# Attention and feed-forward block: score groups of two heads in one row of slots

**Trace summary.** One profiled execution on the slowest core, in us unless ns is written; L12 is line 12 of the kernel. 1 busy time (PEld: TensorE's weight loads), 2 busy tenths in 40 slices (PEclk: granted clock), 3 DMA queues, 4 the chain that ended last, 5 costly groups with the idle time before them and its releaser, 6 DMA issues.

```text
span 346.8 us, 9162 instructions
## 1 busy us (share of the span) xinstructions
PE 314.8 (91%) x3248; PEld 175.2 (51%) x3248; DVE 280.8 (81%) x655; ACT 237.1 (68%) x515; POOL 108.0 (31%) x186
## 2 busy tenths in 40 slices
PE   5958989999999999999999999999999999997792
PEld 5734445455454546455554546454555555553331
DVE  4736668898989888899998898989889988988722
ACT  2413266876959687778778696968777786956771
POOL 2432221424333242324242432434232424300000
PEclk9875789999999999999999999999999999999987
DMA  4231303123231414132322313131413223130000
GB/s 117 70 89 38 93 3 104 44 76 89 59 108 42 109 41 115 27 106 59 81 82 59 107 45 105 51 116 35 113 35 97 69 79 86 42 107 4 19 3 31
DMA packets 28415, 23.88 MB, mean 69 GB/s; under 512 B 5698, under 2 KB 25170, under 8 KB 28370
## 3 DMA queue, kind: packets, MB, share of 16 engines
q1 hardware_dynamic: 28370, 23.29, 24.6%
HBM read 15.47 MB, written 7.34 MB: 66 GB/s over the span
## 4 chain that ended last, share of the span: by engine, by line
PE 52%; SPq 20%; DMA 10%; ACT 5%; issue 5%; DVE 4%; POOL 2%; POOLq 0%; ACTq 0%; DVEq 0%
PE st_bank L846 13%; PE ctx_bank L880 12%; SPq L360 9%; DMA q_rows<-max_rows 7%; PE work L901 6%; PE work L938 5%; SPq L365 5%; PE work L908 5%; PE work L894 4%; SPq L352 3%; DMA q_rows<-q_scratch 2%; ACT probs L502 2%; SPq L392 2%; POOL q_part L325 2%; PE s_bank L853 2%
## 5 line engine op out<-in xcount | busy, mean ns | idle before, releaser
L502 ACT ACTIVATE probs<-st_bank 128x512 f32<-128x512 f32 x248 | 148.4, 603 | 64.1 <-PE st_bank L846 61.2
L647 DVE TENSOR_REDUCE neg_max<-s_bank 128x2 f32<-128x512 f32 x248 | 168.3, 683 | 24.2 <-PE s_bank L853 21.9
L846 PE MATMUL st_bank<-q_rows,k_rows 51*128 51x256 bf16 x496 | 94.3, 274 | 12.8 <-DMA q_rows<-max_rows 4.4
L853 PE MATMUL s_bank<-k_rows,q_rows 48*128 48x256 f16 x496 | 96.6, 279 | 3.7 <-DMA q_rows<-q_scratch 3.7
L880 PE MATMUL ctx_bank<-probs,v_ext 128*32 128x256 f32 x1024 | 69.8, 391 | 1.2 <-ACT probs L502 1.2
L901 PE MATMUL work<-r_hi,w 128*128 128x256 f16 x256 | 61.5, 280 | 2.8 <-DVE r_lo L618 1.0
L846 PEld LDWEIGHTS st_bank<-q_rows,k_rows 51*128 51x128 f16 x496 | 29.0, 94 | 67.9 <-issue 33.7
L901 PE MATMUL work<-r_lo,w 128*128 128x256 f16 x256 | 61.1, 278 | 0.0
L491 ACT ACTIVATE r_hi<-work 128x512 f16<-128x512 f32 x64 | 38.5, 602 | 14.7 <-PE work L901 12.2
L618 DVE SCALAR_TENSOR_TENSOR r_lo<-work,r_hi 128x512 f16<-128x512 f32 x64 | 43.5, 680 | 4.0 <-ACT r_hi L491 4.0
L722 DVE STREAM_TRANSPOSE turned<-ctx_bank 128x256 f32<-128x256 f32 x64 | 28.6, 446 | 22.2 <-PE ctx_bank L880 21.1
(11 more groups left out here) (97 smaller groups left out, 394.5 us busy)
## 6 DMA issues: line engine op xcount, KB each, us to landing
k_rows<-k_scratch SPq DMA_DIRECT2D x64, 96.0 KB
q_rows<-q_scratch SPq DMA_DIRECT2D x64, 96.0 KB
q_scratch<-q_part SPq DMA_DIRECT2D x48, 64.0 KB, 2.0
xin<-x SPq DMA_DIRECT2D x16, 128.0 KB, 2.2
k_scratch<-k_part SPq DMA_DIRECT2D x32, 64.0 KB, 2.0
out<-outs SPq DMA_DIRECT2D x16, 128.0 KB, 1.8
q_rows<-max_rows SPq DMA_DIRECT2D x64, 6.0 KB
w_sb<-w SPq DMA_DIRECT2D x1, 256.0 KB, 2.7
```

What stands on the lines that cost most here:

```text
L502: nc.scalar.activation(probs[head // GROUP % 2][:, head % GROUP, :, :].rearrange("p k q -> p (k q)"), exp_banks(s)[t % len(exp_banks(s))][ ...
L647: nc.vector.tensor_reduce(out=neg_max[:, t // HALF, t % 2, t % HALF // 2, :], in_=max_banks(s)[t % len(max_banks(s))][:, :].rearrange("p ( ...
L846: return mm(banks[t % len(banks)][:, kt * SEQ:(kt + 1) * SEQ], k[:, kt * P:(kt + 1) * P], q, start=True, stop=True)
L853: return mm(banks[t % len(banks)][:, qt * SEQ:(qt + 1) * SEQ], q[:, qt * P:(qt + 1) * P], k, start=True, stop=True)
```

**Old kernel.**

- time, median of two runs: 349.05 us
- the profiled execution: its own time, its span: 348.57 us, 346.8 us
- busy, share of the span: TensorE / VectorE / ScalarE / GpSimd: 91% / 81% / 68% / 31%
- chain that ended last: TensorE / SyncE's queue / DMA / ScalarE / VectorE: 52% / 20% / 10% / 5% / 4%
- DMA, mean over the span: 69 GB/s, 28415 packets
- TensorE clock granted, mean: 0.955

**Reference program.**

```python
# x: 16 batches x 256 tokens x 128 channels, float32; 16 heads of 8 channels
xn = layernorm(x)                                   # no gain, no shift
q, k, v = (split_heads(xn @ w.T * s + b) for ...)   # ternary w
attn = softmax(q k^T / sqrt(8))                     # 256 x 256 for each head and batch
attention = merge_heads(attn @ v) @ w_o.T * s_o + b_o
h = relu(s0 * [xn, -xn] @ W0) * 2                   # W0, W1, W2 of +1 and -1
h = relu(s1 * h @ W1) * 2                           # 512 x 512
out = x + attention + s2 * h @ W2
```

**Patch.** The 16 slots of one head become 8 slots of a pair of heads. In a slot TensorE fills `max_pair` with four products (two heads, two halves of the tokens), VectorE reduces all 1024 columns at once; the same holds for `exp_pair` and ScalarE. Each of them is one tensor of two banks, where before there were two banks of 512 columns in turn. `probs` holds eight heads for each half, contexts come in two groups of eight heads. The parts of q go to DRAM in one store, those of k in another, and DRAM scratch is double. The four operations that cut the maxima move from VectorE to GpSimd. The transposed context is written to `ctxT` directly; scale and bias of v move to the copy of v and to the output bias (`bo_all`). All work is placed in one row of 128 slots, with its own slot for the feed-forward work of the first and the last two batches; work banks are four instead of three.

```diff
-PE_SLOT = {"xT": 0, "l2_0": 0, "l2_1": 1, "qk": 3, "max1": 3, "ctx3": 4, "l0a": 4, "l0b": 5, ...}
+EXP_LAG = 8
+PE_AT = {"maxT0": 5, "maxT1": 9, "o": 22, "q": -10, "l2": -1, "k": -9, "l1_3": -3, "l1_0": -7, "l0a": -10,
+         "ctx1": 16, "ctx0": 12, "v": 1, "l1_1": -5, "l1_2": -6, "xT": -13, "l0b": -9}
+ACT_AT = {"q_mid": -7, "q": -10, "max0": 5, "v": 1, "ffn": -1, "r1a": -5, "max1": 8, "xT": -13, "r0b": -9,
+          "r1b": -3, "r0a": -10, "k": -9}
+DVE_AT = {"r0a": -9, "meanvar": -20, "r1b": -2, "r1a": -4, "stats": -22, "turned1": 17, "r0b": -8, "outs": 22,
+          "back": 20, "rden": 19, "turned0": 13}
+POOL_AT = {"q_lo": -6, "k_lo": -8, "split0": 4, "split1": 7, "q_rest": -7, "xT_lo": -11, "norm": -18,
+           "xres": -12, "ctxn": 19, "y": 3}
+SP_AT = {"rows": -3, "max0": 7, "k_store": -5, "q_store": -4, "x": -24, "out": 24, "max1": 11}
+FFN_LATER = {0: -7, 1: -1, BATCH - 2: 16, BATCH - 1: 16}
+INPUT_LATER = {1: -22}
+def slot_of(table, work, b):
+    later = FFN_LATER if work in FFN_WORK else INPUT_LATER if work in INPUT_WORK else {}
+    return PAIRS * b + table[work] + later.get(b, 0)
...
-        probs = [sb(f"probs{n}", [P, GROUP, TT, SEQ], f32) for n in range(2)]
+        probs = [sb(f"probs{n}", [P, HALF, TT, SEQ], f32) for n in range(2)]
-        s_bank = [bank(f"s_bank{n}") for n in range(2)]
-        st_bank = [bank(f"st_bank{n}") for n in range(2)]
+        max_pair = ctx.enter_context(nc.psum_tensor("max_pair", [P, 4 * SEQ], f32))
+        exp_pair = ctx.enter_context(nc.psum_tensor("exp_pair", [P, 4 * SEQ], f32))
...
-                    for part, ready in ((0, q_hi_ready), (1, q_mid_ready), (2, q_lo_ready)):
-                        s.wait(sp, ready, 1, 0, 1)
-                        sp.dma_start(q_scratch[:, part], q_part[:, part, :]).then_inc(q_stored, 16)
+            eng.wait_ge(q_hi_ready, b + 1)
+            eng.wait_ge(q_mid_ready, b + 1)
+            eng.wait_ge(q_lo_ready, b + 1)
+            eng.dma_start(q_scratch[b % 2].rearrange("r d e t -> (d e) r t"), q_part[:, :, :]
+                          ).then_inc(q_stored[b % 2], 16)
...
+            def split_max(b, half):      # GpSimd
+                nc.gpsimd.tensor_copy(part[:, 0], full).then_inc(max_split_step, 1)
...
+            def exponentials(b, p):
+                act.wait_ge(exp_psum, PAIRS * b + p + 1)
...
+                nc.scalar.activation(
+                    probs[p // GROUP][:, first:first + 2, :, :].rearrange("p h k q -> p (h k q)"),
+                    exp_banks(b, p)[:, :], ACT.Exp, scale=EXP_SCALE).then_inc(probs_ready, 1)
...
+                nc.vector.tensor_reduce(out=neg_max[:, p // GROUP, :, p % GROUP, :],
+                                        in_=max_banks(b, p)[:, :].rearrange("p (x q k) -> p x q k", x=2, q=TT),
+                                        op=ALU.max, axis=AX.X, negate=True).then_inc(max_ready, 1)
...
+            def max_scores(b, p):
...
+                    pe.wait_ge(max_ready, PAIRS * b + p)
+                bank = max_banks(b, p)
+                for qt in range(TT):
+                    for par in range(2):
+                        q, k = (tile_rows(rows, b, 2 * p + par, ROWS) for rows in (q_rows, k_rows))
+                        last = mm(bank[:, (2 * par + qt) * SEQ:(2 * par + qt + 1) * SEQ], q[:, qt * P:(qt + 1) * P],
+                                  k, start=True, stop=True)
+                last.then_inc(max_psum, 1)
...
+            def exp_scores(b, p):
...
+                    at_least(pe, probs_ready, PAIRS * b + p)
...
+            for s in range(FIRST_SLOT, END_SLOT):
+                for b, p in pair_in(s):
+                    max_scores(b, p)
+                for b, p in pair_in(s - EXP_LAG):
+                    exp_scores(b, p)
+                for job, b in due(PE_AT, s):
...
```

More of the change, by code:

```diff
@@ L46 @@
 VC = 32
+TURN = 32
 EPS = 1e-5
@@ L73 @@
[L73 to L115, removed]
@@ new lines, with due, pair_in @@
+L1_BLOCKS = ("l1_0", "l1_1", "l1_2", "l1_3")
+BANK = {"l0a": 0, "l1_0": 0, "maxT0": 0, "maxT1": 1, "xT": 1, "o": 1, "l0b": 1, "v": 1, "k": 2, "l1_2": 2,
+        "l2": 3, "q": 3, "ctx0": 3, "ctx1": 3}
+def slot_of(table, work, b):
+    later = FFN_LATER if work in FFN_WORK else INPUT_LATER if work in INPUT_WORK else {}
+    return PAIRS * b + table[work] + later.get(b, 0)
+def due(table, s):
+    return [(work, b) for work in table for b in range(BATCH) if slot_of(table, work, b) == s]
+def pair_in(s):
+    return [divmod(s, PAIRS)] if 0 <= s < PAIRS * BATCH else []
@@ L124, in build, with at_least @@
+def at_least(eng, sem, v):
+    if v > 0:
+        eng.wait_ge(sem, v)
 def build(nc, x, w4, bqkv, bo, sc7, k0, k1, k2, out):
@@ L317, in rest_q, with part_rows @@
[L317 to L325, removed]
+        def part_rows(par, part):
+            first = par * TILE + part * DH * QPARTS
+            return slice(first, first + DH * QPARTS)
@@ new lines, in load_k @@
+        def load_k(eng, b):
+            eng.wait_ge(k_stored[b % 2], 16 * (b // 2 + 1))
+            at_least(eng, exp_psum, PAIRS * (b - 2))
+            for par, part in itertools.product(range(2), range(KPARTS)):
+                src = k_scratch[b % 2, part, par * DH:(par + 1) * DH].rearrange("d e t -> d (e t)")
+                eng.dma_start(k_rows[b % 3][part_rows(par, part), :],
+                              src.unsqueeze(1).to_broadcast([DH, QPARTS, COLS])).then_inc(rows_loaded[b % 3], 16)
@@ new lines, in _ @@
+            load_q(sp, 0)
+            sp.wait_ge(ones_ready, 3)
+            for n in range(3):
+                for par in range(2):
+                    sp.dma_start(k_rows[n][par * TILE + ROWS:par * TILE + MROWS, :],
+                                 ones[:, :].rearrange("r (x t) -> r x t", x=1).to_broadcast([QPARTS, HALF, SEQ])
+                                 ).then_inc(ones_loaded, 16)
+            for s in range(FIRST_SLOT, END_SLOT):
+                for job, b in due(SP_AT, s):
+                    if job == "max0":
+                        store_max(b, 0)
+                    elif job == "max1":
+                        store_max(b, 1)
+                    elif job == "q_store" and b > 0:
+                        store_q(sp, b)
+                    elif job == "k_store" and b > 0:
+                        store_k(sp, b)
+                    elif job == "rows" and b > 0:
+                        load_k(sp, b)
+                        load_q(sp, b)
+                    elif job == "x" and b > 1:
+                        load_x(b)
+                    elif job == "out":
+                        store_out(b)
@@ new lines, in _ @@
+            for n in range(2):
+                nc.gpsimd.memset(v_ext[n][:, :, :, :], 0.0).then_inc(v_zeroed, 1)
+            pool.wait_ge(v_zeroed, 2)
+            for n in range(2):
+                nc.gpsimd.memset(v_ext[n][:, :, :, DH:DH + 1], 1.0).then_inc(v_ones_ready, 1)
+            for s in range(FIRST_SLOT, END_SLOT):
+                for job, b in due(POOL_AT, s):
+                    if job == "split0":
+                        split_max(b, 0)
+                    elif job == "split1":
+                        split_max(b, 1)
+                    elif job == "ctxn":
+                        normalise_context(b)
+                    elif job == "xT_lo" and b > 0:
+                        split_xT(nc.gpsimd, pool, b)
+                    elif job == "k_lo" and b > 0:
+                        split_k(nc.gpsimd, pool, b)
+                    elif job == "q_rest" and b > 0:
+                        rest_q(nc.gpsimd, pool, b)
+                    elif job == "q_lo" and b > 0:
+                        split_q(nc.gpsimd, pool, b)
+                    elif job == "y":
+                        add_residual(b)
+                    elif job == "xres":
+                        add_bias(b)
+                    elif job == "norm" and b > 0:
+                        normalise(b)
@@ new lines, in _ @@
+            second_layer_weights(1)
+            load_k(act, 0)
+            for s in range(FIRST_SLOT, END_SLOT):
+                for b, p in pair_in(s - EXP_LAG):
+                    exponentials(b, p)
+                for job, b in due(ACT_AT, s):
+                    if job == "max0":
+                        copy_maxima(b, 0)
+                    elif job == "max1":
+                        copy_maxima(b, 1)
+                    elif job == "xT" and b > 0:
+                        copy_xT(b)
+                    elif job == "q" and b > 0:
+                        scale_q(b)
+                        cut_q_hi(b)
+                    elif job == "q_mid" and b > 0:
+                        cut_q_mid(b)
+                    elif job == "k" and b > 0:
+                        scale_k(b)
+                        cut_k_hi(b)
+                    elif job == "r0a":
+                        relu0(b, 0)
+                    elif job == "r0b":
+                        relu0(b, 1)
+                    elif job == "r1a":
+                        relu1(b, 0)
```

(145 more changed lines are left out.)

898 lines of the change are left out of this document (368 added, 530 removed).

**Estimate beforehand.** It took TensorE to bound the steady part. From 349 us it subtracted 8 for the steady batches, 4 for the start, 10 for feed-forward filling the end and 4 for a shorter drain: 323 us, range 309 to 341.

**Outcome.** Change in run time: -9.5%.

The kernel takes 312.67 us after the change (median of 11 runs, 310.96 to 314.82), against 348.26 us before on the same chips (median of 10 runs, 343.31 to 353.19). The ratio is 0.905, with a 95% interval of 0.900 to 0.910: 36 us less. The profiled execution took 312.64 us, its span is 310.8 us.

A forecast was written before the change was run, and what follows sets the result against it.

The forecast's parts named there:

- TensorE is the bound in the steady part: Steady part of the kernel before: TensorE busy 19.51 of 20 us, VectorE 18.07, ScalarE 15.09, so TensorE bounds it.
- A batch takes 17.7 us before: Steady part before: batch of 16 reductions put at about 17.7 us, from 35 reductions in 40 us of records.
- Each border costs 0.1 us, half the groups save 1 to 1.5 us per batch: TensorE's switches into and out of score groups: 0.1 us lost each; 16 groups to 8 saves 1 to 1.5 us per batch.
- Only the borders count on TensorE; none of VectorE's and ScalarE's savings is on its path: Steady part: VectorE's 1.2 and ScalarE's 1.6 us less per batch are off TensorE's path; there only switches count.
- Single banks cost 0.5 us of stalls per batch: Score banks now single: TensorE may fill them only after the last reduction ends; 0.5 us of stalls charged.
- The start gains 4 us, the end 14: First reduction from 22.94 to about 19 us: 4 us; end: feed-forward filling it, about 10, and shorter drain, 4.

**Why the prediction was right in its total and wrong in its parts.**

The time fell from 348.26 to 312.67 us; 323 us was forecast, with a range of 309 to 341. The main cause is the steady stretch: a batch takes 16.54 us where it took 18.91, about 38 us over 16 batches. TensorE is the full engine before and after, and the score groups on it got 1.8 us shorter per batch. Of that, 0.8 us is borders: the score matmuls stand in 8 blocks between full-width work, not in 12, and a pair of borders costs 0.20 us. The other 1.0 us is waits for a free bank or for loaded rows, about 1.3 us per batch before and 0.3 after. Longer context bursts give 0.3 us more. These shares are counted in the two traces.

Two runs show what the gain needs. When the two score groups of each slot were taken apart again, with not one instruction more, the batch took 19.14 us and the kernel 353.56 us: TensorE's order can take back all of it. When VectorE got its old load of maxima back and nothing else changed, the batch took 17.69 us and VectorE was busy 19.23 of 20 us: without a lighter VectorE about half of the gain per batch is lost. Which part of the change removed the waits was not shown by a run of its own. The wide instructions, the new places of the jobs (no slot is left without one) and the fewer stores to DRAM came together.

Point by point:

- *TensorE is the bound in the steady part.* Right. Moving the cuts of the maxima off VectorE in the old kernel lowered VectorE's busy time by 1.5 us in 20 and brought only 1 to 4 us.
- *A batch takes 17.7 us before.* Wrong: 18.91. The prediction counted 35 reductions in 40 us and raised that by 256/248 for missing records. But none is missing: the other 8 of the 256 are the first batch's, which read `st_bank` and stand in a group of their own. And 40 us hold 33.8 reductions on average; this window happened to catch 35. The distance between two records of one operation, twelve batches apart, needs no such count.
- *Each border costs 0.1 us, half the groups save 1 to 1.5 us per batch.* The cost is right, 0.20 us for a pair of borders; the number is not. Four of the 16 slots had no other work on TensorE, so 12 blocks became 8, which saves 0.8 us per batch. Contexts of eight heads in one burst (1.86 us between neighbours, where one of four heads takes 1.00) add about 0.3, which the prediction had not counted in the steady part.
- *Only the borders count on TensorE; none of VectorE's and ScalarE's savings is on its path.* This is the step that failed, and it is why 0.5 us per batch was forecast and 2.37 measured. The prediction put TensorE's waits in the kernel before at nothing. They were about 1.3 us per batch, and 0.3 after. Some of them ended with a reduction (in slot 3, where two score groups followed each other directly, 0.15 us after it in every batch), some with an exponential, some with a DMA. For the old kernel VectorE's share in this was small: its cuts taken away alone brought 1 to 4 us. For the new one it was not: once TensorE needs 16.5 us, VectorE's old load does not fit, and with that load back alone the batch took 1.15 us more. A second engine close behind the first has to be judged against the new period, not the old one.
- *Single banks cost 0.5 us of stalls per batch.* Too much: the chain of reduction and refill runs in every slot, but the waits of TensorE in the batch at 155 to 172 us add up to some 0.3 us (two gaps in front of score groups, 0.19 and 0.14 us longer than the usual 0.20). I put that, without a run that shows it, down to the fact that one reduction of 1024 columns releases both banks before VectorE turns to its other jobs. The old kernel with score groups issued in pairs points the same way: there other jobs of VectorE stand between the two reductions, TensorE lay idle for 16.6 us in 200 until a reduction was over, and the kernel took 366.3 us. Pairs on all three engines, at 512 columns and in the old placement, took 363.03 us.
- *The start gains 4 us, the end 14.* Wrong by sign: the first reduction came 7 us later, and the tail grew by 1 us. The new row moves feed-forward work to the ends. Before the first reduction stood layers zero and one of batch 0 already; layer two of batch 0, layer zero of batch 1 and a piece of its layer one are new there. Behind the last reduction stand now layers one and two of the last batch, where no feed-forward stood before. The middle is 6 us shorter than the 38 us of the periods explain, which I put down to this work. If so, the ends with what they took over cost about 2 us, where 18 were to be gained. With the last two batches' feed-forward put back at its usual place, the kernel lost 1.5 us by the ratios and 5 by the medians, not 10. At the start, TensorE also waits for GpSimd's normalised second batch before it begins the first batch's feed-forward, and when it begins, the granted clock is at its lower level, half of full speed, until 22.7 us (a row of its timeline, and a window):

```profile
15.24 0.69 PE L963 MATMUL work<-ident,xn 128*128 128x128 f32 x2 [6.27 <-POOL xn L468]
```
```profile
12.50:22.70 10.20, 6.96 (x31) 4.26 (x32) 2.90 (x7) 2.15 (x5) 4.64 (x7) 0.50 0.33 102
```

In the kernel before, the feed-forward began at 9.6 us and not at 15.7, and the granted clock up to 23 us was 0.91 on average, where it is 0.78 now.

Two errors of opposite sign nearly cancelled: 36 us too little in the middle (44 us gained where 8 were forecast) and 26 us too much at the ends (18 us to be gained, 8 lost). The range held the time by luck, not by the sum.

What stays open: how much of the gain the new placement holds by itself, and how much the fewer and larger stores. Neither was run alone. The pairs lost time in the old placement, on one engine and on three, which speaks for the placement being needed, but no run separates it from the wider instructions.

About the borders: the Trainium skill, in "TensorEngine Tiling (Array Packing)", Key Properties, says that a change of the tiling mode drains TensorE. The score products use half of the array's rows and the layers all of them; the trace agrees with a cost at each change, 0.20 us for the two changes around a block of score matmuls.

**What to carry to other kernels.**

On a full TensorE, count the changes between small-row and full-width products in the timeline and not in the list of slots, since groups of neighbouring slots may stand together already, and look for the waits between them. Group products of one kind; but grouping on TensorE alone made this kernel 18 us slower, and what worked here was one wide instruction that frees all banks of the group, with the other jobs placed anew. Before a saving on the second-busiest engine is put down as off the path, set its load against the period that is hoped for. And take a period from two records of the same operation some batches apart, never from counts or busy shares in a window.

**What was not expected of the hardware.**

With the cuts of the maxima on VectorE, some of these tiny operations (128 x 16) took about three to four times their usual 0.18 us. VectorE's timeline of the kernel after with VectorE's old load, and GpSimd's of the same time:

```profile
155.61 0.49 DVE L667 CAST max_part<-max_rest 128x16 bf16<-128x16 f32 x1
156.13 0.66 DVE L669 TENSOR_TENSOR max_part<-max_rest,max_part 128x16 bf16<-128x16 f32 x1
```
```profile
155.41 0.65 POOL L407 TENSOR_TENSOR ctxn<-turned,rden 128x256 f32<-128x256 f32 x1 [2.83 <-DVE rden L701]
156.03 0.73 POOL L417 TENSOR_TENSOR y<-ffn,xres 128x256 f32<-128x256 f32 x1
```

The first ends at 156.10, when GpSimd's first operation ends (156.06), the second at 156.79, when its next one ends (156.76). The Trainium skill, in "SBUF — State Buffer", "SBUF: two separate sides", says that VectorE and GpSimd share a pair of ports that one of them holds for a whole instruction while the other waits. On VectorE's side it names instructions with two inputs in SBUF, against a GpSimd instruction that reads SBUF, which the second row is, and those in a two-port mode; whether the first row ran in one, the trace does not tell. The ends of both agree with such a wait. It is 0.8 us in each of twelve batches, on the engine that is full in that kernel, whose period rose by 1.15 us. In the kernel before, with score groups and their reductions and exponentials in pairs, it was 0.9 us in each of twelve batches. With the cuts on GpSimd, as in the change, these operations cannot meet.

The granted clock followed the load at the end: where the last batches' feed-forward did not fill the tail, it was 0.67 on average between 290 and 300 us, a mixture of the two levels of 1.2 and 2.4 GHz; with it there, the clock stayed at 1.00 in the same window of the kernel after:

```profile
290.00:300.00 10.00, 10.00 (x128) 5.53 (x125) 4.40 (x8) 7.53 (x11) 2.14 (x6) 1.00 0.06 16
```
